# FP4 feed-forward stage: the residual as an identity product in the down projection's PSUM bank, the output tile copied by ScalarE

**Trace summary.** The page is one execution under the profiler, slowest core; times in us unless marked ns, Lnnn a source line. Parts: engine busy times, 40 slices in busy tenths (PEclk is TensorE's granted clock), DMA queues, the critical chain, the costliest instruction groups (busy, mean ns, idle before and its releaser), DMA issues.

```text
span 1071.4 us, 23400 instructions
## 1 busy us (share of the span) xinstructions
PE 894.6 (83%) x7015; PEld 613.6 (57%) x7016; DVE 806.5 (75%) x1751; ACT 505.1 (47%) x1401; POOL 451.0 (42%) x408
## 2 busy tenths in 40 slices
PE   3999999996956999999995577887978888657776
PEld 2677777774633666666663355655655556435554
DVE  4799999997566576454544579888888787789996
ACT  3777777774326444444442233333333323155553
POOL 2221121120002632323222778878877634455564
PEclk9999999999785999999998689999999999979997
DMA  3000000070200111111111100000000000000000
GB/s 126 10 12 10 7 10 10 7 280 2 79 1 13 38 42 43 40 43 39 44 37 44 45 25 19 23 15 22 20 17 18 5 5 1 1 1 20 20 18 22
DMA packets 36513, 33.03 MB, mean 31 GB/s; under 512 B 6557, under 2 KB 33181, under 8 KB 36213
## 3 DMA queue, kind: packets, MB, share of 16 engines
q1 hardware_dynamic: 32117, 23.57, 6.8%
q0 software_dynamic: 4352, 8.92, 3.0%
HBM read 23.56 MB, written 8.91 MB: 30 GB/s over the span
## 4 chain that ended last, share of the span: by engine, by line
PE 60%; DVE 28%; issue 6%; ACT 2%; POOL 1%; DMA 1%; DVEq 1%; ACTq 0%; POOLq 0%
PE ps_tr L889 12%; DVE head_max L1407 6%; PE ps_out L904 6%; PE ps_tr L764 6%; PE ps_tr L974 5%; PE ps_nat L775 4%; PE ps_nat L999 4%; PE ps_tr L958 3%; PE ps_out L785 3%; PE ps_nat L897 3%; PE ps_tr L768 3%; DVE shift_hi L1415 3%; DVE blk_scale L1484 2%; DVE probs L1496 2%; DVE probs L1474 1%
## 5 line engine op out<-in xcount | busy, mean ns | idle before, releaser
L560 ACT ACTIVATE probs<-ps_tr,neg_max 128x128 f32<-128x128 f32 x512 | 139.8, 389 | 57.3 <-DVE neg_max L1142 43.3
L442 POOL DMA_INDIRECT xg<-tok_z,slot_tok x72 | 70.4, 977 | 211.7 <-PE ps_in L880 134.4
L889 PE MATMUL ps_tr<-gate_up,xgT 128*128 x288 | 137.6, 601 | 2.1 <-ACT xgT L612 2.1
L481 POOL TENSOR_TENSOR gate_up<-gate_up,head_sum 128x1280 f32<-128x1280 f32 x32 | 94.3, 2946 | 81.2 <-DVE head_sum L1403 81.1
L414 POOL TENSOR_TENSOR slotted<-kT,slot_mask 128x512 f32<-128x512 f32 x32 | 33.3, 1042 | 194.5 <-ACT kT L547 194.5
L1318 DVE COPY y_tile<-ps_out 128x128 f32<-128x128 f32 x72 | 21.0, 292 | 102.1 <-PE ps_out L904 102.1
L1142 DVE TENSOR_REDUCE neg_max<-ps_tr 128x4 f32<-128x512 f32 x128 | 82.1, 682 | 18.2 <-PE ps_tr L768 18.0
L1407 DVE TENSOR_REDUCE head_max<-ps_tr 128x64 f32<-128x1024 f32 x64 | 75.0, 1213 | 26.4 <-PE ps_tr L958 26.3
L673 ACT ACTIVATE gate_up<-ps_tr 128x1024 f32<-128x1024 f32 x64 | 62.9, 1022 | 64.7 <-PE ps_tr L974 64.7
L612 ACT ACTIVATE xgT<-ps_in,beta,gamma 128x128 f32<-128x128 f32 x72 | 33.0, 458 | 126.8 <-PE ps_in L880 126.8
L974 PE MATMUL ps_tr<-shift_hi,identb 128*128 128x512 bf16 x128 | 42.9, 420 | 51.7 <-DVE shift_lo L1417 51.7
(11 more groups left out here) (220 smaller groups left out, 2031.0 us busy)
## 6 DMA issues: line engine op xcount, KB each, us to landing
sorted_y<-y_tile SPq DMA_DIRECT2D x72, 64.0 KB, 1.5
ctxT<-ctxT_dram SPq DMA_DIRECT2D x64, 64.0 KB, 1.8
gate_up<-gate_up_dram SPq DMA_DIRECT2D x1, 4096.0 KB
x_res<-x_dram SPq DMA_DIRECT2D x4, 512.0 KB, 5.7
down<-down_dram SPq DMA_DIRECT2D x1, 2048.0 KB
tok_z<-zn SPq DMA_DIRECT2D x8, 256.0 KB, 2.7
out_dram<-down SPq DMA_DIRECT2D x32, 64.0 KB, 1.6
xg<-tok_z,slot_tok POOLq DMA_INDIRECT x72, 2.5
```

Source lines behind the costliest of these rows:

```text
L481: pool.tensor_tensor(part, part, head_sum[:, u % 2:u % 2 + 1, BY_VECTOR:].broadcast_to([P, H, P - BY_VECTOR]), ALU.mult).then_inc(s1_norm_ ...
L560: ins = act.activation(probs_nat[:, s, j, :], ps_tr[:, s, j * P:(j + 1) * P], ACT.Exp, bias=neg_max[:, u % 2, 4 * s + j:4 * s + j + 1])
L889: pe.matmul(ps_tr[:, 2 * (u % 2) + half, :], xgT[:, u, :], gate_up[:, bass.ds(e, 1), half * F:(half + 1) * F].rearrange("p a f -> p (a f)" ...
```

**Old kernel.**

| | before |
|---|---|
| median of three runs | 1077.09 us |
| the profiled execution, its time | 1073.15 us |
| the profiled execution, its span | 1071.4 us |
| mean granted TensorE clock | 0.939 of full speed |
| busy over the span: PE, DVE, ACT, POOL | 83%, 75%, 47%, 42% |
| busy from 980 to 1010 us, of 30 us: PE, DVE, ACT, POOL | 23.54, 27.94, 17.08, 18.00 us |

**Reference program.**

```python
def fp4_linear(x, w):
    return jnp.einsum('bsk,nk->bsn', fp4_quant_dequant(x), fp4_quant_dequant(w))

def _L1_ffn_ref(x, w_gate, w_up, w_down):          # w_gate, w_up: 352 x 128, w_down: 128 x 352
    gate = fp4_linear(x, w_gate)
    y = fp4_linear(x, w_up)
    h = jax.nn.silu(gate) * y
    return fp4_linear(h, w_down)
...
x = x + _L1_ffn_ref(_layernorm(x, axis=-1), L1_ffn_w_gate, L1_ffn_w_up, L1_ffn_w_down)
```

**Patch.** VectorE no longer adds x. TensorE first multiplies x by the identity into the bank of the down projection, as the first product of its accumulation, and ScalarE copies the finished bank to the output tile. The copy stands first in ScalarE's step, and has the waits that the addition had. The identity product needs the bank to be free (`f_out`), but stands ahead of the wait for the transposed hidden row (`f_T`).

```diff
@@ scalar
+            def copy_out(b, u):
+                act.wait_ge(f_dn, b + 1)
+                wait_past(act, f_store[u], 4 * (b - u))
+                act.copy(out_tile[:, u, :], ps_out[:, 0, 0:128]).then_inc(f_out, 1)
+
             def step_f(i, u):
+                if not known(i) or 3 + FF_LAG <= i <= SLOTS + 2:
+                    copy_out(i - 3 - FF_LAG, (u - 3 - FF_LAG) % RING)
                 if not known(i) or i + 1 < B:
                     x_normalise(i + 1, (u + 1) % RING)
@@ tensor
             def ff_down(b, u):
+                wait_past(pe, f_out, b)
+                pe.matmul(ps_out[:, 0, 0:128], ident[:], x_res[:, bass.ds(b, 1), :].rearrange("p a d -> p (a d)"),
+                          start=True, stop=False)
                 pe.wait_ge(f_T, b + FF_LAG + 1)
-                wait_past(pe, f_out, b)
                 for c in range(3):
-                    mm = pe.matmul(ps_out[:, 0, 0:128], xhT[:, u % 2, 1 + c, :], w_dnT[:, c, :], start=(c == 0), stop=(c == 2))
+                    mm = pe.matmul(ps_out[:, 0, 0:128], xhT[:, u % 2, 1 + c, :], w_dnT[:, c, :], start=False, stop=(c == 2))
                 mm.then_inc(f_dn, 1)
@@ vector
-            def add_ff(b, u):
-                dve.wait_ge(f_dn, b + 1)
-                wait_past(dve, f_store[u], 4 * (b - u))
-                x_b = x_res[:, bass.ds(b, 1), :].rearrange("p a d -> p (a d)")
-                dve.tensor_tensor(out_tile[:, u, :], x_b, ps_out[:, 0, 0:128], ALU.add).then_inc(f_out, 1)
-
             def step_f(i, u):
...
-                if not known(i) or 3 + FF_LAG <= i <= SLOTS + 2:
-                    add_ff(i - 3 - FF_LAG, (u - 3 - FF_LAG) % RING)
```

**Predicted.** VectorE bounds the feed-forward stage before; after, a loop through ScalarE of 4.12 us a step was to take over. 1077.1 us plus 18.6 (17.6 for about 27 steps, 1 for the last) gave 1096 us, range 1084 to 1106.

**Outcome.** The kernel now needs 0.94% more time.

| | before | after |
|---|---|---|
| median, eight runs each | 1075.42 us | 1085.26 us |
| ratio to before, 95% interval | | 1.0094 [1.0072, 1.0116] |
| the profiled execution, its time | 1073.15 us | 1087.9 us |
| the profiled execution, its span | 1071.4 us | 1086.1 us |
| start of the first normalisation of the feed-forward stage | 939.3 us | 943.3 us |

The kernel became slower by 0.94%. In the six traces of this study, one per kernel, the first normalisation of this stage starts between 937.7 and 943.6 us: at 941.4 us or later in the three kernels with the identity product, at 939.3 us or earlier in the three without. Whether that is chance was not tested, and the stages ahead hold the same instructions in all six.

A forecast was written before the change was run, and what follows sets the result against it.

The forecast's parts named there:

- VectorE bounds the stage before, and is worth about 7 us if released: Feed-forward stage: VectorE's additions set the 3.47 us step; removing them would save some 0.22 us in each of 32 steps.
- A loop through ScalarE takes over: Feed-forward step: ScalarE's copy, first, waits for the down products; normalisation, silu and row copy follow, and gate/up wait for these.
- The loop takes 4.12 us: Feed-forward step: TensorE's products, ScalarE's four operations and two hand-overs of about 0.12 us, less 0.3 us overlap, sum to 4.12 us.
- It costs 0.65 us in about 27 steps, 17.6 us: Steps with both gate/up and down: 4.12 us instead of 3.47, 0.65 us more in about 27 steps, 17.6 us.
- The last steps cost 1 us more, for the identity product: Last steps, without gate and up: short on ScalarE, but carrying the identity product, 1 us more.
- The way to the other side, 1070 us: Down products done before ScalarE's copy, which costs only idle time; VectorE's 7 us won, 1070 us; chance of faster 0.1.

**Why the prediction had the loop and the direction right, and the size and the end wrong.**

The main cause of the slowdown is the place of the new output copy, first in ScalarE's step. There it waits for down products that TensorE has not finished, and the normalisation, the silu and the copy of the transposed row, on which TensorE's next products wait, stand behind it. The wait is 2 us in each step, and the step grew from 3.45 to 4.03 us. With this one copy moved behind the row copy, all else the same, the kernel took 1072.48 us instead of 1085.26, 0.29% less than the kernel before. Forecast were 1096 us, 18.6 us more than the 1077.1 us it started from; measured were 9.8 us more than before, in the trace 10.7 us more in this stage.

- **VectorE bounds the stage before, and is worth about 7 us if released.** The direction was right, and the total nearly so: with the copy placed behind the row copy and the identity product left out, the kernel took 1067.85 us, 7.5 us less than before. But 0.22 us in each of 32 steps is not how it came about, and the match is in part luck. The step shrank by 0.17 us (3.45 to 3.28), 3.9 us over 23 steps; the end of the kernel became 2.7 us shorter and the filling of the pipeline 1.2 us longer, so in the trace the stage is 5.4 us shorter. The bound was also close to a second one: TensorE's products, the transposes and the row copy form a loop of their own. The identity product alone, added to the kernel before, raised the step from 3.45 to 3.54 us, although it touches nothing of VectorE.
- **A loop through ScalarE takes over.** Right. With the identity product left out and the copy still first, the step stayed at 3.81 us and the kernel took 1078.75 us, 1.0039 of before.
- **The loop takes 4.12 us.** Slightly high. In the trace after, gate and up start at 991.97 and the down products end at 994.31, 2.34 us (forecast 2.40: the product adds 0.22 and not 0.28 us). The copy starts 0.04 us later, the four operations of ScalarE take 1.53 us from the first start to the last end (990.39 to 991.92; forecast 1.48), and the next gate and up start 0.05 us after: 0.09 us for the two hand-overs, forecast 0.24. That is 3.96 us; the mean of 23 steps is 4.03, with some of 4.1 us.
- **It costs 0.65 us in about 27 steps, 17.6 us.** This step failed: it cost 14.4 us. From the 6th to the 29th row copy the changed kernel takes 92.77 us and the kernel before 79.34, 13.4 us for 23 steps or 0.58 us each, and the one step ahead of them costs 0.6 us too. In the last four steps with gate and up no batch is left to normalise, so the loop is 0.49 us shorter; they took 3.54 us against 3.44 and cost 0.4 us together.
- **The last steps cost 1 us more, for the identity product.** This step failed most, and has the wrong sign. From the 33rd row copy to the end the kernel before takes 15.9 us and the changed one 12.2 us, 3.7 us less. The first of these steps shrinks from 3.44 to 2.05 us: before, the down products in it waited 1.99 us for VectorE's late addition. The next two together shrink from 7.6 to 5.3 us. In them the down products take 0.94 us each time instead of 1.62 and 1.65, and the transposes 0.66 and 0.60 us instead of 1.06 each, 2.25 us in all. Before, TensorE's granted clock falls from 1.00 to 0.50, the 1.2 GHz level, at about 1060.4 us, after it had waited 1.99 us twice for the addition; after the change it is 1.00, the 2.4 GHz level, until the last product is done. The forecast added a term for the product and asked neither what the removed wait for the addition nor what the clock would give back.
- **Which half of the change shortens the end stays open.** With the identity product left out and the copy still first, the stretch from the 33rd row copy to the end took 12.6 us; with the product added to the kernel before and the addition kept on VectorE, it took 12.3 us. Either alone gives nearly all of the 3.7 us.
- **The parts add up.** 13.4 + 0.6 + 0.4 - 3.7 are 10.7 us, the growth of the stage from 132.1 to 142.8 us. Against the forecast of 18.6 us the steps are 3.2 us lower and the end 4.7 us.
- **The way to the other side, 1070 us,** was that the down products are done when ScalarE comes to the copy. ScalarE waited 2.02 us for them, so it was not so. With the copy behind the row copy it is so, and the kernel is 2.8 us faster than before and not 7. Even that does not come from the step: the identity product holds it at 3.50 us, where it is 3.45 before and 3.28 without the product. It comes from the end, which took 25.7 us from the 29th row copy on instead of 29.7.

The Trainium skill, TensorE: Matmul & The Clock Gate, section "What's actually happening", says that the slow clock is the default and that activity releases it. By that rule a product that adds work to an underused TensorE may raise its clock; the trace agrees as far as it goes, with 1.00 against 0.52 at the end of the kernel before with and without the product. It is not needed for the whole effect, as with the copy first and no product the clock stayed at 1.00 until 5.7 us before the end.

The Trainium skill, Perfetto Trace Analysis, section "Optimizing Scalar/DVE Operations", says that offloading to ScalarE may make sense where VectorE is saturated. The runs agree on one condition, the place of the work in ScalarE's order: 0.9971 of the time before with the copy behind the row copy and 1.0094 with the copy first.

**What to carry to other kernels.**

When work moves to a less busy engine, look at what its first wait holds back, not at the engine's busy share: ScalarE was busy for 17 of 30 us and had room for the 0.27 us copy, but a wait at the head of its step put four of its operations and TensorE's products in series. Place an operation that nobody soon needs behind those that feed the limiting engine, where its input is long ready. When a per-step cost is multiplied, count the steps in which every part of the loop is present, and work out the end of the pipeline apart: there the change removed a wait of 1.99 us and kept the clock at 1.00.

**What the runs showed of the hardware that was not expected.**

An added product cost nothing here. Added to the kernel before, with VectorE's addition kept, the identity product takes 0.22 us in each step and lengthened 23 steps by 0.09 us each, 2 us in all. But in the last 8 us of the kernel the granted clock was 1.00, where it had been 0.52 over the last 11 us, and the end became 3.6 us shorter; the time was 0.999 [0.9973, 1.0007] of before.

The clock at the end differs between all kernels without the product. It fell 11 us before the end in the kernel before, 8 us before it with the copy behind the row copy and 5.7 us before it with the copy first (means of the last window 0.52, 0.62 and 0.64). In the three kernels with the product it did not fall before TensorE's work was done. That the product's own activity holds the clock is the likely reading, but the product also changes the idle times: the longest wait for VectorE's addition near the end was 1.79 us, once, instead of 1.99 us twice. A product elsewhere in the step, or idle times of another length, were not tried, so this stays argued.
